# DLRM tower: one of 64 row gathers issued by SyncE row by row, the ids ahead of the zeroing, the copies to the layer input on three engines, the dense layers in pieces

## What was changed

Gather 56 is taken from GpSimd. SyncE (SP) fetches its 128 rows by 128 transfers of one row (512 bytes) each: the row numbers go from one column of `row_ids` by a transfer into one line, `row_line`, four at a time are loaded into registers, and each starts a transfer from `table` at that row. 24 of these rows are issued between the loads of the hot tables, 16 behind the inputs, 16 between the loads of `w1`, and 72 at the end. The ids are made ready on VectorE ahead of the zeroing of its part of `emb`, and GpSimd zeroes 272 samples of it in place of 224. The second half of the first hot table is loaded by SyncE in place of ScalarE. The copies into `z` are dealt out in single copies among VectorE, ScalarE and, for the last block, GpSimd, whose copies stand behind its gathers. The last step's 8 samples go to `z` without `merged` and without those copies: TensorE writes their products in the layout of `z`, by four narrow products per sample, and two masked copies by VectorE put them there. Layers 1 and 2 become units of one quarter and one half for the scheduler, whose estimates and hand-set priorities are new, too; one of the warming matmuls ahead of the work is gone.

```diff
 HOT_PIECE = 2
+SP_GATHER = 56
+SP_LOAD = 4
+ROWS_BY_TABLES, ROWS_BEHIND_X = SP_LOAD * (NH - 3), 16
 PIECES_HOT = len(CHUNKS) // HOT_PIECE
...
+PAIRED = range(0, 8)
+DIRECT = range(STEPS-1,STEPS)
...
+SHARES = [(8, 8, 0), (8, 8, 0), (9, 7, 0), (9, 7, 0), (6, 6, 4)]
...
-WARM, WARM_BETWEEN, WARM_LAST = 7, 2, 4
+WARM, WARM_BETWEEN, WARM_LAST = 6, 2, 4
 SPREAD_IDS = 2
-PAD_SPLIT = 288
+PAD_SPLIT = 240
 TABLES_IN_HALVES = 2
-W1_AT, W2_AT = [71, 74, 77, 80], [83, 86]
+W1_AT, W2_AT = [66, 69, 72, 75], [78, 81]
 FIRST_PART = 4 * 32
...
+def pool_gathers(k):
+
+    return [g for g in step_gathers(k) if g != SP_GATHER]
...
+PER_DIRECT = max((step_samples(k)[1] - step_samples(k)[0] for k in DIRECT), default=0)
...
+def parts(n, engine):
+
+    first = sum(SHARES[n][:engine])
+    end = first + SHARES[n][engine]
+    middle = (first + end + 1) // 2
+    return [range(first, middle), range(middle, end)] if end - first > 1 else [range(first, end)] if end > first else []
...
+DIRECT_FROM = step_samples(DIRECT.start)[0] if DIRECT else B
...
-        gathered = sb("gathered", [P, G_RING, D], F32)
+        gathered = sb("gathered", [P, G_RING + 1, D], F32)
+        row_line = sb("row_line", [1, P], I32)
...
+        def direct_columns(k, h):
+
+            first, end = step_samples(k)
+            both = p_z[:, k % Z_RING, 0:(end - first) * 2 * CQ].rearrange("p (n h t) -> p n h t", h=2, t=CQ)
+            return both[:, :, h, :]
+
+        def direct_z(k):
+
+            first, end = step_samples(k)
+            return z[:, :, first:end].rearrange("p t n -> p n t")
...
-        def copy_to_z(copy, n, s, signal):
-
-            first, end = BLOCK_AT[n] // GROUP, BLOCK_AT[n + 1] // GROUP
-            if first in PAIRED_GROUPS:
-                source = merged_pairs[32 * s:32 * s + SLOTS, first - PAIRED_GROUPS.start:end - PAIRED_GROUPS.start, s % PAIR]
-            else:
-                source = merged[32 * s:32 * s + SLOTS, single_group(first):single_group(first) + end - first]
-            for j in range(4):
+        def copy_to_z(copy, n, copies, signal):
+
+            first, end = BLOCK_AT[n] // GROUP, min(BLOCK_AT[n + 1], DIRECT_FROM) // GROUP
+            for i in copies:
+                s, j = divmod(i, 4)
+                if first in PAIRED_GROUPS:
+                    source = merged_pairs[32 * s:32 * s + SLOTS, first - PAIRED_GROUPS.start:end - PAIRED_GROUPS.start, s % PAIR]
+                else:
+                    source = merged[32 * s:32 * s + SLOTS, single_group(first):single_group(first) + end - first]
                 dst = z[32 * j:32 * j + SLOTS, 0:columns(j), first * GROUP:end * GROUP]
                 dst = dst.rearrange("p t (g s) -> p g t s", s=GROUP)
                 last = copy(dst[:, :, :, s], source[:, :, j * CQ:j * CQ + columns(j)])
...
+        def gather_slot(g):
+
+            return G_RING if g == SP_GATHER else g % G_RING
...
+            def rows(first, count):
+
+                for r in range(first, first + count, SP_LOAD):
+                    _, values = nc.values_load_multi_w_load_instructions(
+                        row_line[:, r:r + SP_LOAD], engines=(mybir.EngineType.SP,), min_val=0, max_val=TABLE_ROWS - 1,
+                        skip_runtime_bounds_check_because="the ids are clamped to their tables")
+                    for i, row in enumerate(values):
+                        sp.dma_start(gathered[r + i:r + i + 1, gather_slot(SP_GATHER), :],
+                                     table[bass.ds(row, 1), :]).then_inc(rows_in, 16)
+
             sp.dma_start(ids_raw[:], gather_ids).then_inc(ids_in, 16)
             sp.dma_start(tab[:, 0, half(0, 0)], hot_tables[0][:, half(0, 0)]).then_inc(tab_in[0], 16)
+            sp.dma_start(tab[:, 0, half(0, 1)], hot_tables[0][:, half(0, 1)]).then_inc(tab_half_in[0], 16)
...
+                if e == TABLE_RING - 1:
+                    sp.wait_ge(ids_ready, 1)
+                    sp.dma_start(row_line[:], row_ids[:, SP_GATHER:SP_GATHER + 1], allow_slow_non_contiguous=True).then_inc(row_line_in, 16)
+                else:
+                    if e == TABLE_RING:
+                        sp.wait_ge(row_line_in, 16)
+                    rows(SP_LOAD * (e - TABLE_RING), SP_LOAD)
             sp.wait_ge(tab_in[NH - 1], 16)
             sp.dma_start(x_sb[:], x_t).then_inc(x_in, 16)
             sp.dma_start(second_sb[:], second).then_inc(second_in, 16)
+            sp.dma_start(first_direct[:], direct[:, 0]).then_inc(dense_in, 16)
+            sp.dma_start(second_direct[:], direct[:, 1]).then_inc(dense_in, 16)
             for j in range(4):
                 n = columns(j)
                 sp.dma_start(z[32 * j + SLOTS:32 * j + PAD, 0:n, :], x_rows[j, SLOTS:PAD, 0:n, :]).then_inc(dense_in, 16)
             sp.dma_start(z[96:128, columns(3):CQ, :], x_rows[3, :, columns(3):CQ, :]).then_inc(dense_in, 16)
+            rows(ROWS_BY_TABLES, ROWS_BEHIND_X)
             for t in range(CQ):
                 sp.wait_ge(chunk_done, W1_AT[t])
                 sp.dma_start(w1_sb[:, t, :], w1[:, t, :]).then_inc(dense_in, 16)
+                rows(ROWS_BY_TABLES + ROWS_BEHIND_X + SP_LOAD * t, SP_LOAD)
             for i in range(2):
                 sp.wait_ge(chunk_done, W2_AT[i])
                 sp.dma_start(w2_sb[:, 2 * i:2 * i + 2, :], w2[:, 2 * i:2 * i + 2, :]).then_inc(dense_in, 16)
             sp.dma_start(w3_sb[:], w3).then_inc(dense_in, 16)
             sp.dma_start(b2_sb[:], b2).then_inc(dense_in, 16)
+
+            first = ROWS_BY_TABLES + ROWS_BEHIND_X + SP_LOAD * CQ
+            rows(first, P - first)
...
-                for g in step_gathers(k):
+                for g in pool_gathers(k):
                     if g >= G_RING:
                         pool.wait_ge(t_done, step_of(g - G_RING) + 1)
                     nc.gpsimd.indirect_dma_start(
-                        gathered[:, g % G_RING, :], None, table,
+                        gathered[:, gather_slot(g), :], None, table,
                         bass.IndirectOffsetOnAxis(row_ids[:, g:g + 1], 0)).then_inc(gather_in[k], 16)
+            for k in range(STEPS):
+                pool.wait_ge(gather_in[k], 16 * len(pool_gathers(k)))
+            for n in range(BLOCKS):
+                for copies in parts(n, 2):
+                    pool.wait_ge(second_merged, steps_for(min(BLOCK_AT[n + 1], DIRECT_FROM)))
+                    copy_to_z(nc.gpsimd.tensor_copy, n, copies, z_copied_pool)
...
-            nc.vector.memset(emb[:, 0:PAD_SPLIT, SLOTS:PAD], 0.0).then_inc(pad_ready, 1)
-
-            dve.wait_ge(ids_line_in, 16)
-            nc.vector.tensor_copy(line_r(0), hot_raw[0:1, 0, :]).then_inc(ids_line_ready, 1)
             dve.wait_ge(ids_in, 16)
             nc.vector.tensor_scalar(ids_clamped[:], ids_raw[:, 0:NGATHER], 0.0, ids_raw[:, NGATHER:NGATHER + 1],
                                     ALU.max, ALU.min).then_inc(ids_step, 1)
             dve.wait_ge(ids_step, 1)
             nc.vector.tensor_scalar(row_ids[:], ids_clamped[:], ids_raw[:, NGATHER + 1:NGATHER + 2], None, ALU.add).then_inc(ids_ready, 1)
-            for e in range(1, SPREAD_IDS):
+            dve.wait_ge(ids_line_in, 16)
+            for e in range(SPREAD_IDS):
                 nc.vector.tensor_copy(line_r(e), hot_raw[0:1, e, :]).then_inc(ids_line_ready, 1)
+
+            nc.vector.memset(emb[:, 0:PAD_SPLIT, SLOTS:PAD], 0.0).then_inc(pad_ready, 1)
...
+            def merge_direct(k):
+
+                if k == DIRECT.start:
+                    dve.wait_ge(dense_in, 16 * N_DENSE)
+                first, end = step_samples(k)
+                dve.wait_ge(inter_done, k + 1)
+                nc.vector.copy_predicated(direct_z(k), first_direct[:, 0:end - first, :], direct_columns(k, 0)).then_inc(first_copied, 1)
+                dve.wait_ge(first_copied, k + 1)
+                nc.vector.copy_predicated(direct_z(k), second_direct[:, 0:end - first, :], direct_columns(k, 1)).then_inc(second_merged, 1)
...
-            act.dma_start(tab[:, 0, half(0, 1)], hot_tables[0][:, half(0, 1)]).then_inc(tab_half_in[0], 16)
...
+                if SP_GATHER in step_gathers(k):
+                    pe.wait_ge(rows_in, 16 * P)
...
+                if k in DIRECT:
+                    first, end = step_samples(k)
+                    for n in range(first, end):
+                        for j in range(4):
+                            from_slot = 0 if j == 0 else CQ
+                            slots = emb[:, n, from_slot:from_slot + 2 * MERGED].rearrange("p (h q) -> p h q", h=2)
+                            slots = slots[:, :, j * CQ - from_slot:(j + 1) * CQ - from_slot]
+                            last = nc.tensor.matmul(p_z[PAD * j:PAD * j + PAD, k % Z_RING, (n - first) * 2 * CQ:(n - first + 1) * 2 * CQ],
+                                                    emb[:, n, :], slots, start=True, stop=True)
...
+            def layer1(n, c):
+
+                if c == 0:
+                    pe.wait_ge(z_copied_dve, parts_until(n, 0))
```

(128 more changed lines are left out.)

19 lines of the change are left out of this document (10 added, 9 removed).

## The computation

```python
e = jnp.stack([tbl_0[ids[:, 0]], tbl_1[ids[:, 1]], ..., tbl_25[ids[:, 25]]], axis=1)   # 512 x 26 x 128
combined = jnp.concatenate([e, r_dense_x[:, None, :]], axis=1)
interact = jnp.einsum('bfd,bgd->bfg', combined, combined)
z = interact[:, _TRIU_I, _TRIU_J]                                                       # 512 x 351
h = jnp.concatenate([z, r_dense_x], axis=1)
h = jnp.maximum(h @ W_top1 + b_top1, 0.0)     # W_top1 479 x 512
h = jnp.maximum(h @ W_top2 + b_top2, 0.0)     # W_top2 512 x 256
y = h @ W_top3                                # W_top3 256 x 1
```

## The kernel as it stood

| | before |
|---|---|
| time, median of 3 runs | 103.45 us (103.41 to 103.7) |
| time of the profiled execution | 103.76 us |
| its span | 102.0 us |
| PE busy | 93.8 us (92%) |
| VectorE (DVE) busy | 70.7 us (69%) |
| ScalarE (ACT) busy | 60.8 us (60%) |
| GpSimd (POOL) busy | 67.5 us (66%), 65.4 us of it in the 64 gathers |
| granted TensorE clock | 1.0 |
| chain that ended last | POOL 55%, issue 18%, DMA 10%, PE 10%, DVE 3%, ACT 2% |

### Profiler output for the unedited kernel

One profiled execution on the slowest core, in us unless ns is written; L12 is line 12 of the kernel. 1 busy time (PEld: TensorE's weight loads), 2 busy tenths in 40 slices (PEclk: granted clock), 3 DMA queues, 4 the chain that ended last, 5 costly groups with the idle time before them and its releaser, 6 DMA issues.

```text
span 102.0 us, 3316 instructions
## 1 busy us (share of the span) xinstructions
PE 93.8 (92%) x1375; PEld 76.6 (75%) x1375; DVE 70.7 (69%) x196; ACT 60.8 (60%) x122; POOL 67.5 (66%) x73
## 2 busy tenths in 40 slices
PE   5999899999999969999989999999998799987891
PEld 2256568887888668888859998999967789767780
DVE  5689999999999999999107999950249012299210
ACT  3397974967959298426460493950539623499542
POOL 6477787777777887787777777777777777700000
PEclk9999999999999999999999999999999999999999
DMA  2899848678688774847865222122221222210000
GB/s 27 285 306 334 314 72 341 177 241 307 144 356 250 214 309 122 185 89 198 265 215 142 58 58 53 51 58 51 56 53 51 56 53 61 51 32 0 6 6 1
DMA packets 6619, 14.40 MB, mean 141 GB/s; under 512 B 1942, under 2 KB 2070, under 8 KB 6589
## 3 DMA queue, kind: packets, MB, share of 16 engines
q1 hardware_dynamic: 4410, 9.73, 27.6%
q0 software_dynamic: 2048, 4.20, 18.2%
q10 hardware_dynamic: 146, 0.27, 0.7%
HBM read 14.18 MB, written 0.00 MB: 139 GB/s over the span
## 4 chain that ended last, share of the span: by engine, by line
POOL 55%; issue 18%; DMA 10%; PE 10%; DVE 3%; ACT 2%; ACTq 0%
POOL gathered L342 55%; DMA gathered<-in_table,row_ids 10%; PE p L585 4%; PE p_t L542 2%; DVE emb L354 1%; ACT z L248 1%; PE p_z L566 1%; PE p_t L601 1%; PE p L601 1%; ACT h L481 1%; ACT emb L462 0%; PE p L609 0%; PE p_t L609 0%; DVE mask L357 0%; DVE blank L348 0%
## 5 line engine op out<-in xcount | busy, mean ns | idle before, releaser
L342 POOL DMA_INDIRECT gathered<-in_table,row_ids x64 | 65.4, 1022 | 20.5 <-issue 18.3
L374 DVE TENSOR_SCALAR mask<-hot_shifted 128x512 fp32r<-128x512 f32 x86 | 31.9, 433 | 1.3 <-ACT hot_shifted L438 1.3
L526 PE MATMUL p<-mask,high 128*128 128x512 f32 x86 | 27.6, 401 | 0.0
L532 PE MATMUL p<-mask,low 128*128 128x512 f32 x86 | 27.0, 395 | 0.4 <-DVE low L383 0.4
L532 PEld LDWEIGHTS p<-mask,low 128*128 128x128 f32 x86 | 15.8, 188 | 4.6 <-DVE low L383 1.5
L526 PEld LDWEIGHTS p<-mask,high 128*128 128x128 f32 x86 | 15.6, 188 | 3.7 <-ACT high L449 0.5
L585 PE MATMUL p<-z,w_sb 128*64 128x64 f32 (+1 forms) x224 | 15.6, 246 | 2.2 <-DVE z L248 1.2
L585 PEld LDWEIGHTS p<-z,w_sb 128*64 128x64 f32 (+1 forms) x224 | 14.9, 161 | 2.7 <-DVE z L248 1.3
L449 ACT CAST high<-tab 128x512 fp32r<-128x512 f32 (+1 forms) x20 | 12.1, 651 | 6.2 <-DMA tab<-in_hot_table 5.3
L454 ACT COPY emb<-p 128x512 f32<-128x512 f32 (+1 forms) x10 | 10.6, 1058 | 7.2 <-PE p L532 7.1
L383 DVE TENSOR_TENSOR low<-tab,high 128x512 fp32r<-128x512 f32 (+1 forms) x20 | 14.4, 718 | 0.0
(11 more groups left out here) (45 smaller groups left out, 73.6 us busy)
## 6 DMA issues: line engine op xcount, KB each, us to landing
tab<-in_hot_table SPq DMA_DIRECT2D x5, 512.0 KB, 3.9
hot_raw<-in_hot_ids SPq DMA_DIRECT2D x8, 256.0 KB, 4.7
tab<-in_hot_table SPq DMA_DIRECT2D x3, 640.0 KB, 4.5
w_sb<-in_w SPq DMA_DIRECT2D x6, 256.0 KB
gathered<-in_table,row_ids POOLq DMA_INDIRECT x64, 3.7
tab<-in_hot_table SPq DMA_DIRECT2D x3, 256.0 KB, 4.5
tab<-in_hot_table ACTq DMA_DIRECT2D x1, 256.0 KB, 4.3
x_sb<-in_x_t SPq DMA_DIRECT2D x1, 256.0 KB, 3.3
```

The lines of the kernel that those rows point to most:

```text
L342: nc.gpsimd.indirect_dma_start(gathered[:, g % G_RING, :], None, table, bass.IndirectOffsetOnAxis(row_ids[:, g:g + 1], 0)).then_inc(gather ...
L374: nc.vector.tensor_scalar(mask[:, m % MASK_RING, :], hot_shifted[:, e % TABLE_RING, :], float(-c), None, ALU.is_equal).then_inc(mask_ready, 1)
L526: nc.tensor.matmul(p_1[:, e % 2, :], high[:, e % TABLE_RING, c * D:(c + 1) * D], mask[:, m % MASK_RING, :], start=(c == 0), stop=False)
L532: nc.tensor.matmul(p_1[:, e % 2, :], low[:, e % TABLE_RING, c * D:(c + 1) * D], mask[:, m % MASK_RING, :], start=False, stop=(c == HC[e] - ...
```

## On the chip

The kernel now needs 20.9% more time.

The changed kernel takes 124.87 us (median of 4 runs, 124.59 to 125.39) against 103.43 us for the kernel before in the same session (4 runs, 103.0 to 103.7): the ratio is 1.209, with a 95% interval of 1.206 to 1.212. It is slower by 21.4 us; 100.6 us was forecast.

A forecast was written before the change was run, and what follows sets the result against it. Behind the masks the kernel was taken as bounded by GpSimd's gathers. Last rows 1.8 us sooner (one gather fewer, earlier ids) plus 1.0 us from the tail made 2.8 us, so 100.6 us, range 99.2 to 102.6.

The forecast's parts named there:

- the rows would be in time: On SyncE: the last 72 rows, issued from about 53 us, would be there when wanted at about 83 us.
- strongest rival: SyncE's register loads over 0.6 us per four rows make gather 56 late; at 0.6 us a row, about 108 us; slower 0.12.
- what stands behind a late row: End of the kernel, if late: gather 56 lands at 96 us and the time is about 108 us.
- the tail: Last transpose to layer 1 of the last block, 4.7 us: last eight samples skip copies, 1.0 us counted of possible 2.5.
- a gather less: On GpSimd: one gather fewer saves 1.24 us.
- the earlier ids: At the start: id operations 0.5 to 0.6 us sooner on VectorE, GpSimd's first gather at about 3.7 instead of 4.25.

## Afterwards

### Why the prediction was wrong

**The main cause.** SyncE could not bring 128 rows by register in the time it had, and that is what the 21.4 us are. TensorE wanted the rows of gather 56 at 84.35 us (that is where its transposes start when the rows cost SyncE nothing); the last row was issued at 104.1 us and the transposes started at 105.41. With the rows for free, by one transfer of 128 fixed rows, the kernel took 102.09 us; with the 128 transfers in their places but from fixed addresses 102.39; with gather 56 back on GpSimd 103.07; with the rows by register 124.87. Nothing else in the change costs 21 us. The number behind it is 0.56 us a row (68 rows in 38.27 us) against 0.30 us for a transfer of fixed address (68 in 20.16). The surplus is one register load for four rows, 0.55 us long and with 0.80 us between the issues around it, and 0.10 us of address work a row; both sizes are read from the trace (loads 9.3 us of the last 68 rows, address work 6.7), and no run took one away without the other. With a single register load in place of 32, and the address work of only four rows, the 68 rows took 22.31 us and the kernel 102.37 us. The Trainium skill ("DMA: Bandwidth & Descriptors", Latency and other measured facts) gives a `tensor_load` a floor of about 600 ns; the 32 here have a median of 552 and a least of 468, a little below it.

**The step that failed: the rows would be in time.** The prediction took them as landing by about 83 us and left the opposite to a chance of 12%. It named the right mechanism as its strongest rival, with 0.6 us a row (measured 0.56) and 108 us, so it had the price and refused it. Two things were wrong with it. First, the weight: 128 rows in the 72 us between the first rows (11 us) and 83 us is 0.56 us a row even for an engine that has nothing else to do, and the only small issue in sight, 0.26 us, held no load and no address. There was no row for the new operation, and an operation without a row deserves a wide bound, not a chance of 12%. Second, the rival itself was too mild. It tied a late gather to register loads of over 0.6 us; they took 0.55, and the rows were late all the same, because it let the last 72 rows start at 53 us, where the weights went out before. The kernel has 68 rows there and 60 ahead of and between the weights, and these 60 cost SyncE their time as well: `b_sb`, the last of the dense inputs, was issued at 64.96 in place of 52.59 us (at 55.97 with the rows from fixed addresses), and work on the last 68 rows began at 65.4. So the last row was issued at 104.1 us and not at the 96 us of the rival: 12.4 us of later start, less 2.4 us for four rows fewer and about 2 us for the slightly lower price (0.57 us a row, with the first load).

**The term that was too small: what stands behind a late row.** The rival put 12 us between the last row and the end; from the last issue (104.1) to the output (122.07) it was 18.0. From the transposes to the output it took 14.2 us with the rows for free (84.35 to 98.54) and 16.7 in the changed kernel (105.41 to 122.07). The order of TensorE is fixed, so layer 2 of the third block waited behind the transposes, though its inputs were there, and nearly all of the tail came after the row. It also ran slower: while TensorE stood idle for 12.1 us the granted clock fell, 0.65 in the mean of the hole and 0.55 in the 5.6 us after it, between the two levels of 1.2 and 2.4 GHz. 16 matmuls of layer 2 took 3.62 us there and 2.02 us at full clock, the four transposes 1.08 and 0.66. The two make 2.0 of the 2.5 us of difference. The Trainium skill ("TensorE: Matmul & The Clock Gate", What's actually happening) has a gate that goes to half clock after idle time; the trace agrees, 1.0 in the 12 us before the hole and 0.55 behind it, and in a kernel that issued all the weights ahead of the last 84 rows, and whose TensorE stood idle for 17.67 us, 0.50 from 92 us until the rows came.

The windows of the changed kernel show it: the hole, the work after it, and the rest (window us, length, busy time and instructions of each engine, PEclk, DMA share, GB/s).

```profile
93.30:105.40 12.10, 0.00 (x0) 0.02 (x1) 2.11 (x10) 1.40 (x5) 0.00 (x0) 0.65 0.01 3
105.40:111.00 5.60, 5.59 (x86) 5.25 (x86) 0.14 (x1) 2.06 (x6) 0.00 (x0) 0.55 0.00 0
111.00:123.60 12.60, 9.68 (x320) 8.32 (x318) 4.22 (x16) 4.86 (x18) 1.07 (x4) 1.00 0.02 4
```

**The earlier wait for the weights was not a cause.** It is the most visible stall of the middle, 6.39 us, and it also lowered the clock (0.60 in the 5.6 us behind it). Issuing all weights ahead of the last 84 rows removed that wait and started layer 1 at 64.41 in place of 68.40 us, and the kernel took 125.78 us (one run), no less than 124.87. All that is gained ahead of the row is spent waiting for the row.

**The gains, had the rows been in time.** The sum was 1.24 us for a gather less, 0.54 for the earlier ids and 1.0 for the tail.
- The gather and the ids: they were there in the traces. With 63 gathers on GpSimd the last one started at 85.98 to 86.03 us in five traces of six (86.43 in the other), against 87.90 before: 1.9 us, where 1.24 + 0.54 = 1.8 was forecast. The first gather did start earlier by 0.54 us (3.71 in place of 4.25). With all 64 on GpSimd only 0.32 us of that was left at the last one (87.58), but that trace is of an execution of 103.93 us, 0.9 above the median of its kernel, so the two gains can't be told apart to better than some tenths.
- The tail: nothing. From the start of the last gather to the output it was 12.50 us before, 12.55 with the rows for free and 12.98 with the rows from fixed addresses. With the rows for free, the 4.7 us from the last transpose to layer 1 of the last block did fall, to 3.8 (89.51 to 93.27), but the transpose came later behind its gather: 3.5 us after the gather's start in place of 2.6. The rows had landed by then (the last two gathers took 2.4 and 2.5 us to land); TensorE, busy for all of 83 to 88 us, still had the last layer of the third block and the products of a step to do. And the copies of the other 56 samples, which skip nothing, ran from 90.61 to 92.33 us, with the masked copies of the last eight behind them on VectorE until 92.91; layer 1 of the last block started 0.36 us later. What shortening the one without the other is worth was not tried; the rows only show that both chains end within 0.6 us of each other.

So the forecast 2.8 us were 1.3 us in time (102.09 against 103.36, ratio 0.9897, interval 0.9845 to 0.9948), even with the rows for free. The two traces differ by 1.9 us, as the traced execution before was 0.4 us above its median and the other 0.2 below. The tail's 1.0 us is missing by either measure; the other 0.5 us is missing in the medians only, and its cause stays open.

### What to carry to other kernels

Before work is moved to an idle engine, multiply the whole count by the cost of one on that engine, with every instruction that one needs (load, address, issue), and set it against the deadline of the last one; an engine that waits for 47 us of a trace is not free if it needs 128 times 0.56 us. Its other work moves too: here the last of the dense inputs, behind the first 60 rows, went out 12.4 us later. A cost that no row of the profile shows is the one to distrust, and a rival built on it should get a large chance or be priced from the nearest rows to its end. Where the order of the consumer is fixed, one late item holds back everything behind it, and removing other stalls ahead of it gives nothing.

### What the runs showed of the hardware

- A register load on SyncE from on-chip memory (one for four values) took 468 to 717 ns, median 552, and left 0.80 us between the row transfers on either side of it.
- Issuing a transfer of one 512-byte row took 0.23 to 0.25 us of its own (medians 228 and 253 ns); back to back they came every 0.30 us with fixed addresses, 0.33 us with a ready register, and about 0.42 us with the address worked out for each.
- 128 such transfers among the others hardly disturbed the kernel: from fixed addresses it took 102.39 and 102.41 us in two runs, with a single transfer in their place 102.09 (four runs, 101.88 to 102.30).
